# Subject weights of the first conditioning picked by TensorE products with 0/1 rows instead of by multiply and reduce on VectorE and GpSimd

### Which function is being tuned?

```python
def _L0_cond_ref(x, subjects, weights):      # x (32, 32, 256), weights (8, 32, 32)
    w = weights[subjects]
    out = jnp.einsum('bct,bcd->bdt', x, w)
    return out

def _L0_ffn_ref(x, Wr, Wg, Wu, Wd):          # x (32, 32, 256) -> 1024 rows
    xf = x.reshape(N, Hh)
    logits = jnp.einsum('nh,eh->ne', xf, Wr)
    gate = jax.nn.softmax(logits, axis=-1)
    top2_val, top2_idx = jax.lax.top_k(gate, 2)
    ...
    g = jax.nn.silu(jnp.einsum('nh,eih->eni', xf, Wg))
    u = jnp.einsum('nh,eih->eni', xf, Wu)
    out_e = jnp.einsum('eni,ehi->enh', g * u, Wd)
    y = jnp.einsum('ne,enh->nh', comb, out_e)

x = x + _L0_ffn_ref(_L0_cond_ref(x, itok, L0_cond_weights), ...)
x = x + _L1_ffn_ref(_L1_cond_ref(x, ..., itok), ...)
```

### What was edited?

The 8 matrices now lie on the partitions, in two sets of 128 rows, as two 128x32 operands inside the constants `cst0`. VectorE compares the broadcast index with each partition's subject and multiplies the result with rows of the unit matrix, which gives 0/1 rows (`pick`). TensorE multiplies these with the weights, 4 products for each pair of tiles, and VectorE spreads the picked weights from PSUM over the blocks as before. TensorE takes picking and conditioning in turns. The transfers of `wsub` and `idx_t` go; that of `idx` moves to the front. On ScalarE the rounding of the first two weight chunks moves: chunk 0 behind the first half of `act_f`, chunk 1 behind `act_hi`.

```diff
--- before.py
+++ after.py
@@ -74,7 +74,10 @@
 CB_F, CB_HI, CB_LO, CB_N = 0, E0, 2 * E0, 3 * E0
 SPREAD = 2
 CI_IOTA, CI_BLK, CI_AD = 0, E1, E1 + BG
-CI_N = CI_AD + 4
+CI_SUB = CI_AD + 1
+CI_EYE = CI_AD + 4
+CI_W = CI_EYE + S
+CI_N = CI_W + 2 * S
 
 CT_LT, CT_THR = 0, E1 * E1
 CT_ROW = CT_THR + NT
@@ -129,8 +132,8 @@
 
         comb_b0, comb_b1, combT, small, sel_raw = carve(w1_raw, [N, N, N, SM_SPLIT, SPREAD * P])
         _, sel, combT_r = carve(w1_lo, [3 * N + SM_SPLIT + SPREAD * P, SPREAD * P, N])
-        wsel8, wblk, *prod = carve(w1_gu1, [NT * S * SUBJ, NT * P] + [HALF] * 4)
-        wsel8 = wsel8.rearrange("p (t d j) -> p t d j", t=NT, d=S)
+        pick, wblk, *prod = carve(w1_gu1, [2 * N, NT * P] + [HALF] * 4)
+        pick = pick.rearrange("p (q b c) -> p q b c", q=2, c=S)
         wblk = wblk.rearrange("p (t b d) -> p t b d", t=NT, b=BG)
         comb_b = [comb_b0, comb_b1]
 
@@ -252,7 +252,7 @@
         out_ps = [Y[0][i][:, 0:H] for i in range(2)]
 
 
-        s_in = {k: sem("in_" + k) for k in ("cst", "idx", "small", "wsub", "xtok0", "xtok1", "xT", "cst0", "cst1", "routers", "idx_t", "sel")}
+        s_in = {k: sem("in_" + k) for k in ("cst", "idx", "small", "xtok0", "xtok1", "xT", "cst0", "cst1", "routers", "sel")}
         s_raw = [sem(f"raw_landed{i}") for i in range(2)]
         s_comb = [sem(f"comb_landed{i}") for i in range(2)]
         s_scr = sem("scratch_written")
...
@@ -330,11 +330,6 @@
         def dn_cols(st):
             return slice(2 * KIN[st] * P, WIDTH[st])
 
-        def select_subject(eng, t):
-            dim = [P, t.stop - t.start, S, SUBJ]
-            return eng.tensor_tensor(wsel8[:, t], wsub[:].rearrange("p s d -> p d s").unsqueeze(1).broadcast_to(dim),
-                                     subj_oh[:, t].unsqueeze(2).broadcast_to(dim), ALU.mult)
-
         tail_cols = slice(0, KH * P)
 
         def rows(tail):
@@ -361,9 +356,8 @@
 
         @block.sync
         def _(sp):
-            sp.dma_start(idx_ti[:], d["idx_t"]).then_inc(s_in["idx_t"], 16)
+            sp.dma_start(idx_i[:], d["idx"].broadcast_to([P, B])).then_inc(s_in["idx"], 16)
             sp.dma_start(cst0[:], d["cst0"]).then_inc(s_in["cst0"], 16)
-            sp.dma_start(wsub[:], d["wsub"]).then_inc(s_in["wsub"], 16)
             sp.dma_start(x_tok[:, 0:NT // 2], d["x_tok"][:, 0:NT // 2]).then_inc(s_in["xtok0"], 16)
             sp.dma_start(x_tok[:, NT // 2:], d["x_tok"][:, NT // 2:]).then_inc(s_in["xtok1"], 16)
 
@@ -383,7 +377,6 @@
                                  ).then_inc(s_comb[par], 16)
 
             raw_first(L0)
-            sp.dma_start(idx_i[:], d["idx"].broadcast_to([P, B])).then_inc(s_in["idx"], 16)
             sp.dma_start(cst[:], d["cst"]).then_inc(s_in["cst"], 16)
             sp.dma_start(routers[:], d["routers"]).then_inc(s_in["routers"], 16)
             sp.dma_start(sel_raw[0:CB_N], d["sel"]).then_inc(s_in["sel"], 16)
@@ -453,10 +446,6 @@
 
         @block.gpsimd
         def _(pool):
-            pool.wait_ge(s_in["wsub"], 16)
-            pool.wait_ge(s_soh, 1)
-            select_subject(nc.gpsimd, slice(NT // 2, NT)).then_inc(s_ws8, 1)
-
             def low(st, c, par):
 
                 for rounded, split, w in ((s_whi, s_wg, gu_cols(st)), (s_whd, s_w, dn_cols(st))):
@@ -563,16 +552,17 @@
                 chunk_of(st, st + 1)(c, c % 2)
 
 
-            round_weights(L0, 0, 0)
-            round_weights(L0, 1, 1)
             for s in range(2):
                 act.wait_ge(s_xc, s + 1)
                 for m in range(KH):
                     A.activation(act_f[:, m, half(s)], Y[m][s][:], ACT.Copy).then_inc(s_actf, 1)
+                if s == 0:
+                    round_weights(L0, 0, 0)
             for s in range(2):
                 for m in range(KH):
                     act.wait_ge(s_actf, s * KH + m + 1)
                     A.activation(act_hi[:, m, half(s)], act_f[:, m, half(s)], ACT.Copy).then_inc(s_acth, 1)
+            round_weights(L0, 1, 1)
             act.wait_ge(s_rlg, 1)
             A.activation(r_ex[:, :, 0:E0], r_lg[:, :, 0:E0], ACT.Exp).then_inc(s_exp, 1)
             for n in range(4):
@@ -716,25 +706,32 @@
             V = nc.vector
             blkm = cst0[:, CI_BLK:CI_BLK + BG]
 
-            dve.wait_ge(s_in["idx_t"], 16)
-            chain(V.tensor_copy(idx_t[:], idx_ti[:]))
-            dve.wait_ge(s_in["cst0"], 16)
-            V.tensor_tensor(subj_oh[:], cst0[:, CI_IOTA:CI_IOTA + SUBJ].unsqueeze(1).broadcast_to([P, NT, SUBJ]),
-                            idx_t[:].unsqueeze(2).broadcast_to([P, NT, SUBJ]), ALU.is_equal).then_inc(s_soh, 1)
-            dve.wait_ge(s_soh, 1)
-            dve.wait_ge(s_in["wsub"], 16)
-            for q in range(4):
-                t = slice(q * NT // 4, (q + 1) * NT // 4)
-                if q < 2:
-                    chain(select_subject(V, t))
-                else:
-                    dve.wait_ge(s_ws8, 1)
-                chain(V.reduce_sum(wsel[:, t], wsel8[:, t], axis=AX_X))
-                dim = [P, NT // 4, BG, S]
-                V.tensor_tensor(wblk[:, t], wsel[:, t].unsqueeze(2).broadcast_to(dim),
-                                blkm.unsqueeze(1).unsqueeze(3).broadcast_to(dim), ALU.mult).then_inc(s_blk, 1)
             dve.wait_ge(s_in["idx"], 16)
             chain(V.tensor_copy(idx_f[:], idx_i[:]))
+            dve.wait_ge(s_in["cst0"], 16)
+            for q in range(2):
+                V.tensor_scalar(subj[:, q], idx_f[:], cst0[:, CI_SUB + q:CI_SUB + q + 1], None, ALU.is_equal).then_inc(s_soh, 1)
+            dve.wait_ge(s_soh, 2)
+
+            def rows_to_pick(g):
+                b, dim = slice(2 * BG * g, 2 * BG * (g + 1)), [P, 2, 2 * BG, S]
+                V.tensor_tensor(pick[:, :, b], subj[:, :, b].unsqueeze(3).broadcast_to(dim),
+                                cst0[:, CI_EYE:CI_EYE + S].unsqueeze(1).unsqueeze(1).broadcast_to(dim), ALU.mult).then_inc(s_pick, 1)
+
+            def on_blocks(g):
+                dve.wait_ge(s_ws8, g + 1)
+                t, dim = slice(2 * g, 2 * g + 2), [P, 2, BG, S]
+                V.tensor_tensor(wblk[:, t], pick_ps[g].unsqueeze(2).broadcast_to(dim),
+                                blkm.unsqueeze(1).unsqueeze(3).broadcast_to(dim), ALU.mult).then_inc(s_blk, 1)
+
+            rows_to_pick(0)
+            rows_to_pick(1)
+            on_blocks(0)
+            rows_to_pick(2)
+            on_blocks(1)
+            rows_to_pick(3)
+            on_blocks(2)
+            on_blocks(3)
             V.tensor_scalar(lmask[:], idx_f[:], cst0[:, CI_AD:CI_AD + 1], None, ALU.is_equal).then_inc(s_cb16, 1)
             dve.wait_ge(s_in["cst"], 16)
             V.tensor_copy(tri[:], cst[:, CS_TRI:CS_TRI + P]).then_inc(s_cb16, 1)
@@ -1160,14 +1157,35 @@
             A = slice(None)
 
 
-            for s in range(2):
-                pe.wait_ge(s_in[f"xtok{s}"], 16)
-                for t in range(s * NT // 2, (s + 1) * NT // 2):
-                    pe.wait_ge(s_blk, t // 2 + 1)
+            def pick_weights(g):
+                pe.wait_ge(s_pick, g + 1)
+                for t in range(2 * g, 2 * g + 2):
+                    for q in range(2):
+                        last = T.matmul(pick_ps[g][:, t - 2 * g], pick[:, q, t * BG:(t + 1) * BG].rearrange("p b c -> p (b c)"),
+                                        cst0[:, CI_W + q * S:CI_W + (q + 1) * S], start=q == 0, stop=q == 1)
+                last.then_inc(s_ws8, 1)
+
+            def condition(g):
+                s = g // 2
+                if g % 2 == 0:
+                    pe.wait_ge(s_in[f"xtok{s}"], 16)
+                pe.wait_ge(s_blk, g + 1)
+                for t in range(2 * g, 2 * g + 2):
                     for m in range(KH):
                         last = T.matmul(Y[m][s][:, (t % 4) * P:(t % 4 + 1) * P], x_tok[:, t, m * P:(m + 1) * P],
                                         wblk[:, t].rearrange("p b d -> p (b d)"), start=True, stop=True)
-                last.then_inc(s_xc, 1)
+                if g % 2:
+                    last.then_inc(s_xc, 1)
+
+            pe.wait_ge(s_in["cst0"], 16)
+            pick_weights(0)
+            pick_weights(1)
+            condition(0)
+            pick_weights(2)
+            condition(1)
+            pick_weights(3)
+            condition(2)
+            condition(3)
 
             def logits(ps, done, off, ne):
                 pe.wait_ge(s_in["routers"], 16)
@@ -1587,6 +1605,10 @@
     cst0[:, CI_IOTA:CI_IOTA + E1] = np.arange(E1)
     cst0[np.arange(P), CI_BLK + np.arange(P) // S] = 1
     cst0[:, CI_AD] = np.arange(P) // RANK
+    for q in range(2):
+        cst0[:, CI_SUB + q] = np.arange(P) // S + q * SUBJ // 2
+    cst0[np.arange(P), CI_EYE + np.arange(P) % S] = 1
+    cst0[:, CI_W:CI_W + 2 * S] = a["L0_cond_weights"].reshape(2, P, S).transpose(1, 0, 2).reshape(P, 2 * S)
     cst1 = np.zeros((P, CT_N), np.float32)
     cst1[:, CT_LT:CT_LT + E1 * E1] = np.tril(np.ones((E1, E1)), -1).reshape(-1)
     cst1[:, CT_THR:CT_THR + NT] = P * np.arange(NT)
```

(12 more changed lines are left out.)

### What did one profiled run look like?

One profiled execution on the slowest core, in us unless ns is written; L12 is line 12 of the kernel. 1 busy time (PEld: TensorE's weight loads), 2 busy tenths in 40 slices (PEclk: granted clock), 3 DMA queues, 4 the chain that ended last, 5 costly groups with the idle time before them and its releaser, 6 DMA issues.

```text
span 418.3 us, 6135 instructions
## 1 busy us (share of the span) xinstructions
PE 399.8 (96%) x1931; PEld 325.7 (78%) x1931; DVE 226.7 (54%) x514; ACT 148.1 (35%) x349; POOL 165.7 (40%) x153
## 2 busy tenths in 40 slices
PE   1999999999989999999999999999999999999995
PEld 1877888888768888888887878888888888888784
DVE  6975545454695312212217687566555555555457
ACT  2445343434343433333425352434232232222140
POOL 3600222113124242344232212776777777743400
PEclk9999999999999999999999699999999999999999
DMA  7501523434261223331110125862333334311194
GB/s 234 188 5 50 176 90 90 139 124 131 70 253 62 96 95 127 126 125 39 33 36 7 38 90 153 187 203 83 107 102 100 102 105 105 108 64 63 64 358 143
DMA packets 17207, 46.78 MB, mean 112 GB/s; under 512 B 3466, under 2 KB 6050, under 8 KB 16874
## 3 DMA queue, kind: packets, MB, share of 16 engines
q1 hardware_dynamic: 12666, 34.07, 25.2%
q0 software_dynamic: 4512, 12.33, 9.7%
HBM read 38.10 MB, written 8.29 MB: 111 GB/s over the span
## 4 chain that ended last, share of the span: by engine, by line
PE 84%; DVE 11%; ACT 2%; issue 1%; DMA 1%; SPq 0%; DVEq 0%; ACTq 0%
PE gu L1152 13%; PE gu L1154 12%; PE gu L1153 12%; PE y L1436 10%; PE gu L1419 7%; PE y L1152 5%; PE y L1154 5%; PE y L1153 5%; PE gu L1428 2%; PE gu L1371 2%; PE gu L1416 2%; PE gu L1421 2%; PE gu L1417 2%; DVE act_f L1113 2%; PE gu L1351 1%
## 5 line engine op out<-in xcount | busy, mean ns | idle before, releaser
L464 POOL TENSOR_TENSOR w_lo<-w_raw,w_hi 128x512 fp32r<-128x512 f32 (+3 forms) x44 | 52.8, 1221 | 155.9 <-ACT w_hi L525 141.3
L1152 PE MATMUL gu<-act_hi,w_hi 128*128 128x512 f32 x196 | 79.4, 405 | 0.7 <-DVE hid L789 0.7
L1154 PE MATMUL gu<-act_hi,w_lo 128*128 128x512 f32 x196 | 77.7, 397 | 0.0
L1153 PE MATMUL gu<-act_lo,w_hi 128*128 128x512 f32 x196 | 77.6, 396 | 0.0
L549 ACT ACTIVATE hid_hi<-hid 128x512 fp32r<-128x512 f32 x46 | 29.0, 633 | 89.7 <-DVE hid L789 48.2
L499 POOL DMA_INDIRECT y_k<-w_raw,put x47 | 46.3, 984 | 27.7 <-DVE w_raw L1071 18.9
L789 DVE TENSOR_TENSOR hid<-silu,gu 128x512 f32<-128x512 f32 x24 | 16.5, 686 | 68.6 <-PE gu L1154 68.5
L1436 PE MATMUL y<-w_dn,t_hidT 88*128 x188 | 48.3, 380 | 0.6 <-DVE t_hidT L1078 0.6
L802 DVE TENSOR_TENSOR hid_lo<-hid,hid_hi 128x512 fp32r<-128x512 f32 x46 | 31.7, 691 | 27.6 <-ACT hid_hi L549 26.8
L1152 PEld LDWEIGHTS gu<-act_hi,w_hi 128*128 128x128 f32 x196 | 37.4, 191 | 9.5 <-DVE hid L789 1.2
L1154 PEld LDWEIGHTS gu<-act_hi,w_lo 128*128 128x128 f32 x196 | 37.4, 191 | 8.9
(11 more groups left out here) (226 smaller groups left out, 701.6 us busy)
## 6 DMA issues: line engine op xcount, KB each, us to landing
w_raw<-in_wc SPq DMA_DIRECT2D x8, 576.0 KB, 3.7
w_raw<-in_w SPq DMA_DIRECT2D x11, 384.0 KB, 3.1
w_raw<-in_w_gu SPq DMA_DIRECT2D x8, 352.0 KB, 4.3
w_gu<-in_w_gu SPq DMA_DIRECT2D x8, 352.0 KB, 4.7
w_gu<-y_k SPq DMA_DIRECT2D x5, 512.0 KB, 6.3
w_raw<-scr SPq DMA_DIRECT2D x8, 256.0 KB, 4.0
w_dn<-in_w_dn SPq DMA_DIRECT2D x1, 1936.0 KB
w_raw<-in_ws SPq DMA_DIRECT2D x5, 384.0 KB, 3.0
```

Source lines behind the costliest of these rows:

```text
L464: nc.gpsimd.tensor_tensor(w_lo[par][:, w], w_raw[par][:, w], w_hi[par][:, w].bitcast(F32), ALU.subtract).then_inc(split, 1)
L1152: T.matmul(out, w[0], x[0], start=start, stop=False)
L1153: T.matmul(out, w[0], x[1], start=False, stop=False)
L1154: return T.matmul(out, w[1], x[0], start=False, stop=stop)
```

### What were the times without the change?

| | |
|---|---|
| time, median of 3 runs | 421.6 us (420.75 to 421.64) |
| profiled execution: its own time, its span | 420.1 us, 418.3 us |
| TensorE busy | 399.8 us, 96% of the span |
| VectorE, ScalarE, GpSimd busy | 226.7, 148.1, 165.7 us |
| chain that ended last, by engine | TensorE 84%, VectorE 11%, ScalarE 2% |
| longest wait of TensorE, on VectorE's block matrices (0 to 60 us) | 9.6 us in 2 waits, the longest 8.8 us |

### What was predicted before the run?

The prediction took the start, where TensorE idles until 8.80 us, to bound one serial chain: 421.6 - 1.8 + 1.4 = 421.2 us, stated as 421.0 us because the earlier start may carry more, range 419.3 to 422.4 us.

### Faster or slower?

Change in run time: +0.96%.

| | before | after |
|---|---|---|
| time, median | 421.42 us (17 runs, 419.97 to 422.29) | 425.63 us (16 runs, 421.38 to 427.31) |
| ratio | | 1.0096, 95% interval 1.0069 to 1.0122 |
| profiled execution, span | 418.3 us | 424.8 us |
| mean granted clock over the span | 0.991 | 0.994 |

The changed kernel is 1% slower. Its executions do not spread evenly: with the profiled one they fall into three groups, 421.4 to 422.3 us (3 of them), 424.2 to 425.8 us (6) and 426.8 to 427.3 us (8). One more, of 427.71 us, counts as a slow run and is left out. The profile (426.77 us) is one of the last group, so what is read from it is the change at its dearest.

The account below looks back on a forecast made before the run.

Parts of the forecast that it names:

- TensorE starts near 4.7 us: Kernel start: after VectorE's comparisons and first 0/1 rows, TensorE starts near 4.7 us instead of idling until 8.80 us.
- The 1.3 us that VectorE was said to need: Kernel start: two comparisons and a first block of 0/1 rows on VectorE take some 1.3 us after 3.2 us.
- About 20 of 64 loads and products at the slow rate, 44 at the fast one, done at 14.8 us: Picking and conditioning on TensorE: about 20 at the slow rate take 5.1 us, 44 at the fast one 5.0 us.
- 1.8 us won at the start: Router products start at 14.6 to 14.8 us instead of 16.41 us, a gain of 1.8 us.
- what is won or lost at the start passes to the end: Behind the first 17 us: one serial chain, so the start's gain reaches the end unless something takes it back.
- 1.4 us given back to GpSimd: VectorE's routing: waiting out GpSimd operations moved there by ScalarE's later rounding returns 1.4 us of the 1.8 us.
- The 0.4 us charged to the gates' product: VectorE's routing: the product of the gates loses about 0.4 us to GpSimd.
- The subtraction of the maximum, charged with 1.0 us: VectorE's routing: the subtraction of the logits' maximum loses about 1.0 us to GpSimd.
- The strongest way to the other side: Slow rate holds longer, start gains only 0.6 us, routing loses 2 us in three operations: 423.0 us; chance of slower 0.21.

### Why was the prediction wrong?

The forecast was 421.0 us with a range to 422.4 us; the median was 425.63 us against 421.42 us.

**The main cause.** The change fills a wait of TensorE with 32 thin picking products (32 columns behind each 128x128 load), mixed in among the conditioning's. With them TensorE stayed at its low level, 1.2 GHz, for much longer: until 31 us in the profiled execution, where in the kernel before it was at the high one before 16.4 us. That made the conditioning end 3.0 us later, added 3.2 us to the router products (6.83 us for 3.64 us) and spaced the first gate and up products 0.43 us apart instead of 0.23 us; the routing's first products on TensorE began 7.76 us later. With the picking products made 128 columns wide and nothing else in TensorE's order or count changed, the rise came near 10 us, the kernel took 418.72 us, and the profiled span was 8.1 us shorter than that of the changed kernel. By the ratios to the kernel before (0.9969 against 1.0096) the width is worth 5.3 us: the low level was the whole loss, and with the early rise the change gains 0.31% (interval 0.14 to 0.47%).

**TensorE starts near 4.7 us.** It started at 5.62 us. The 1.3 us that VectorE was said to need were right (1.26 us from its first comparison to TensorE's start), but the comparisons began at 4.36 us and not at 3.2 us. The broadcast of the index, now needed first, was used at 3.67 us, where the smaller table before it was used at 2.35 us, and the comparisons then waited 0.51 us more for the constants, which the picked matrices and the unit matrix had made larger. A miss of 0.9 us.

**About 20 of 64 loads and products at the slow rate, 44 at the fast one, done at 14.8 us.** This is the step that failed. In the profiled execution all 64 ran at the slow rate and took 14.0 us, to 19.6 us, and the 32 router products behind them too. The forecast gave no reason for the number 20: it let the rise come 5.1 us after TensorE's start, whatever TensorE works on. What it works on decides as well: the same 64 instructions with the picking products 128 columns wide rose near 10 us. In the changed kernel with only ScalarE's rounding put back, the traced execution rose near 18.5 us, so the rise also moves from one execution to the next.

**TensorE without idle time.** Between 5.62 us and 30.9 us TensorE had none in the changed kernel's profile, and its 128x128 loads took 0.33 us all along; from 31.2 us on they took 0.19 us. The page "TensorE: Matmul & The Clock Gate" of the Trainium skill, under "What's actually happening", says that the throttled state is the default and that activity releases it. The trace agrees that the low level comes first; that TensorE is never idle was not enough here to leave it soon.

**1.8 us won at the start.** It was a loss of 3.0 us. With the picking products 128 columns wide the router products began at 15.07 us, 1.3 us sooner than before, and with useless dense products ahead of the first pick at 14.25 us, 2.2 us sooner (416.84 us). So the size holds when the level does. That what is won or lost at the start passes to the end held too: between the changed kernel and the one with wide picks it was 8.1 us at the routing's products and 8.1 us at the end.

**1.4 us given back to GpSimd.** That VectorE waits GpSimd out was right. The sum was 0.4 us too large, and its parts were partly wrong, so that the sum came near by some luck. It did not matter in the changed kernel, where TensorE was late itself; it is measured where TensorE is fast. With the picking products 128 columns wide VectorE's product for the gates took 0.71 us and its cast of the indices 0.70 us, each ending with a GpSimd operation; with ScalarE's rounding also put back they took 0.22 and 0.20 us, and the routing was 1.0 us shorter. The 0.4 us charged to the gates' product were right (0.5 us); the cast, which cost the other 0.5 us, was not charged. The subtraction of the maximum, charged with 1.0 us, lost nothing: it took 0.22 us, although a GpSimd subtraction ran from before its start until after its end, in the changed kernel (26.54 us, inside an operation of 26.44 to 28.26 us) as with wide picks. The page "SBUF — State Buffer" of the Trainium skill, under "SBUF: two separate sides", calls the pair of ports that VectorE and GpSimd share an exclusive lock held for the whole instruction. The trace agrees for the two operations that waited, as both end within 0.1 us of GpSimd's instruction. The subtraction did not wait; it reads its large operand, the logits, from PSUM, but whether that is the reason was not tried. Putting the rounding back in the changed kernel alone changed nothing that can be told (425.47 us).

**The strongest way to the other side.** "The slow rate holds longer" was named, with 423.0 us. The direction was right, the price too low: the start was to gain 0.6 us and lost 3.0 us, and the low level went on through the router products and most of the first gate and up products.

**Open.** Three runs of the changed kernel took 421.4 to 422.3 us; a level that rises early would give such a time, but no trace of one was taken. What shifts the rise from one execution to the next was not tried, and neither was how the order alone acts: with all picks first and the conditioning in one stretch behind them the level rose inside that stretch, but the kernel took 422.65 us, 1.6 us less than the changed kernel by the ratios, with intervals that overlap.

### What carries over to other kernels?

Before work is moved to an idle TensorE at the start of a kernel, ask what the level of its clock will be under it: loads of 128x128 with few columns behind them went with half rate for 25 us in this kernel's profile, although TensorE was never idle. What helped here was to make such products wider (0.31% below the kernel before) or to put them behind a dense stretch (0.85% below); to gather them ahead of the dense work left the kernel 0.58% above it. Measure enough executions to see groups. Ahead of the first rise, check the level by the duration of like weight loads, not by the granted clock.

### What was not expected of the hardware?

- TensorE without idle time from 5.62 to 30.9 us, and at 1.2 GHz all along (loads of 0.33 us); with four times as many columns in half of its products the rise came near 10 us, and near 11.6 us in a second kernel with such products.
- The mean granted clock read 1.00 in that stretch. After a first rise it does show a fall: 0.50 from 20 to 24 us in the kernel with useless products ahead, with the same loads of 0.33 us.
- The level can be lost again during or just behind the router products (8 columns behind each 128x128 load): it happened in the profiled executions with the rounding put back, alone (loads of 0.33 us until 28.3 us) and with wide picks (until 25 us), and in both kernels with useless products ahead (from about 17 us and about 20.7 us). In the second layer the kernel before shows it too, during its router products of 18 columns (clock 0.52 from 230 to 235 us).
- In the kernel before, with the level raised ahead of time by useless products, it was low again after waits of TensorE's loads of 1.62 and 1.19 us.
- A VectorE product of two SBUF tiles and a cast from SBUF to SBUF, 0.2 us each, waited up to 0.5 us for GpSimd; a subtraction that reads PSUM did not, inside the same kind of GpSimd operation.
